# A decoder layer on one core: the part from the last attention pass on written out engine by engine, gate products of six chunks behind the passes, two buffers

## The edit

Seven passes stay in the Python loop, and everything from the eighth on is written out as a fixed order of instructions and waits for each engine, in which `cross_out`, normalisations and the feed-forward products of several chunks are interleaved. The gates of chunks 0 and 1 are still made in the passes; those of chunks 2 to 7 come behind them. The normalised chunks that wait for their gate are kept in buffers of their own (`x1nT_sets`). `on`, `yT`, `z_full`, `zT`, `x2n`, `x2nT`, `uT` and the small tiles of the norms have two buffers each, which lie in memory of weights that are no longer needed then. The 18 products of zeros behind the passes (6, 4 and 8) are gone. For the last chunk the context is multiplied by the Gram matrix of the weights (`cross_keys`, two float32 products) instead of the queries (six products).

```diff
+    IN_PASS = 2
...
-        x1nT = pair("x1nT", [P, KT, TOK])
+        x1nT_sets = [pair(f"x1nT{n}", [P, KT, TOK]) for n in range(4)]
...
+        on = sixth_of(0, TPC), sixth_of(1, TPC)
+        yT = sixth_of(2, KT), sixth_of(3, KT)
+        z_full = sixth_of(4, KT), sixth_of(5, KT)
...
 # TensorE, inside a pass
-                if i > 0 and not last:
+                gated = 0 < i <= IN_PASS
+                if gated:
                     pe.wait_ge(wag_lo, 2)
                     pe.wait_ge(q_sb, i + 2)
                     pe.wait_ge(x1nT_hi, i)
-                    cross_gate(i - 1, g_bank[0], (x1nT_lo, i))
...
+                    features(g_bank[0], wg, 0, x1nT_of(i - 1), w_ps, (x1nT_lo, i))
+                if i > IN_PASS:
+                    pe.wait_ge(q_sb, i + 2)
                     pe.wait_ge(x1nT_hi, i)
-                    cross_queries(i - 1, u_bank[0])
...
+                    cross_queries(i - 1, g_bank[0], (x1nT_lo, i))
+                attention_turn(o_bank, i)
...
 # TensorE, behind the passes
-            for i in range(NC):
+            for i in range(NC - 1):
                 attention(i)
...
+            features(u_bank[3], wg, 0, x1nT_of(2), w_ps)
+            attention_turn(g_bank[0])
+            features(u_bank[0], wg, 0, x1nT_of(3), w_ps)
...
+            pe.wait_ge(xf_sb, 1)
+            last_cross_scores()
+            cross_values(6, u_bank[0])
+            features(g_bank[1], wg, 0, x1nT_of(4), w_ps)
             pe.wait_ge(aT_sb, 1)
+            cross_out(0, o_bank)
+            cross_out(1, u_bank[1])
+            features(u_bank[3], wg, 0, x1nT_of(5), w_ps)
+            features(g_bank[0], wg, 0, x1nT_of(6), w_ps)
+            cross_out(2, c_bank)
+            pe.wait_ge(on_sb, 2)
+            turn(u_bank[2], on[0], yT_ps)
...
-                if not tail and turns is None:
-                    stay_awake(8)
...
-            stay_awake(6)
...
-            stay_awake(4)
-            second(1, True, False, None, False)
-            second(2, True, True, True, True)
-            with pe.Fori(3, NC - 2) as j:
-                second(j, True, True, True, True)
-            second(NC - 2, True, True, True, False)
-            second(NC - 1, True, True, False, False)
-            second(NC, True, False, False, False)
+            pe.wait_ge(x2na_sb, 3)
+            turn(u_bank[3], x2n[1], x2nT_ps)
+            features(u_bank[0], wup, 0, x2nT[0], up_ps, (x2nT_lo, 3))
+            pe.wait_ge(moe_sb, 4)
+            tokens([(u_bank[1], 0), (g_bank[0], 0)], x2nT[0], wex, D + E, 0, ex_ps)
+            tokens(both(g_bank[1]), zT[0], wo, D, 0, z_ps, (zTp_lo, 3))
+            pe.wait_ge(uT_lo, 3)
+            features(u_bank[0], wup, 0, x2nT[1], up_ps, (x2nT_lo, 4))
...
+            tokens(both(c_bank), uT[1], wdn, D, 0, dn_ps, (uT_lo, 8))
```

More of the change, by code:

```diff
@@ L196, in halves, with gate, z_lo @@
             return bank[:, 0:n].rearrange("p (k n) -> p k n", k=KT)
[L198 to L222, removed]
+        def gate(engine, c, k, done):
+            engine.tensor_tensor(z_full[c % 2][:, k, :], yT[c % 2][:, k, :], wT_all[:, k, c, :],
+                                 ALU.mult).then_inc(done, 1)
+        def z_lo(engine, c, done):
+            engine.tensor_tensor(zT[c % 2][1], z_full[c % 2], zT[c % 2][0].bitcast(F32),
+                                 ALU.subtract).then_inc(done, 1)
+        VALUE_ORDER = (0, 1, 2, 3, 4, 5, 7, 6)
         O_BANKS = (o_bank, g_bank[1])
         WAKE = 26
-        EX_BANKS = (s_bank[1], g_bank[0])
         block = ctx.enter_context(nc.Block())
@@ L266, in _ @@
                 spread_values(c)
-            with sp.Fori(0, NC - 1) as c:
+            for c in range(NC - 1):
                 sp.wait_ge(out_sb, c + 1)
@@ L365, in scale_and_shift, with norm3 @@
                 pool.tensor_tensor(shift[:, :], neg_mean[:, :], rs[:, :], ALU.mult).then_inc(sh, 1)
[L367 to L374, removed]
+            def norm3(c):
+                scale_and_shift(c, norm_o, nm3, pe3, ps3, sh3, gn_eps)
@@ L386, in add_moe @@
                                    ALU.add).then_inc(out_sb, 1)
+            norm2(6)
+            norm2(7)
+            pool.wait_ge(ag3, 2)
             norm3(0)
-            norm3(1, 1)
-            gate(pool, 0, 0)
-            z_lo(0)
+            pool.wait_ge(ag3, 4)
+            norm3(1)
+            pool.wait_ge(ag3, 6)
             norm3(2)
-            z_lo(1)
-            norm4(0)
-            norm4(1)
[L396 to L406, removed]
+            pool.wait_ge(ag3, 8)
+            norm3(3)
+            pool.wait_ge(ag3, 10)
+            norm3(4)
+            pool.wait_ge(yT_sb, 5)
+            gate(pool, 2, 0, z0p_sb)
+            pool.wait_ge(ag4, 2)
+            norm4(0)
+            pool.wait_ge(ag3, 12)
+            norm3(5)
+            pool.wait_ge(zTd_lo, 2)
+            pool.wait_ge(zT_hi, 3)
@@ new lines, in _ @@
+            z_lo(pool, 2, zTp_lo)
+            pool.wait_ge(zT_hi, 4)
+            z_lo(pool, 3, zTp_lo)
+            pool.wait_ge(ag4, 4)
+            norm4(1)
+            pool.wait_ge(yT_sb, 9)
+            pool.wait_ge(zTp_lo, 1)
+            gate(pool, 4, 0, z0p_sb)
+            pool.wait_ge(ag4, 6)
+            norm4(2)
+            pool.wait_ge(ag3, 14)
+            norm3(6)
+            pool.wait_ge(ag4, 8)
+            norm4(3)
+            pool.wait_ge(dn_sb, 1)
+            pool.wait_ge(moe_sb, 2)
@@ new lines, in _ @@
+            add_moe(0)
+            pool.wait_ge(zT_hi, 5)
+            z_lo(pool, 4, zTp_lo)
+            pool.wait_ge(moe_sb, 4)
+            pool.wait_ge(dn_sb, 2)
+            add_moe(1)
+            pool.wait_ge(ag3, 16)
+            norm3(7)
+            pool.wait_ge(zT_hi, 7)
+            z_lo(pool, 6, zTp_lo)
+            pool.wait_ge(ag4, 10)
+            norm4(4)
+            pool.wait_ge(dn_sb, 3)
+            pool.wait_ge(moe_sb, 6)
+            add_moe(2)
+            pool.wait_ge(ag4, 12)
@@ new lines, in _ @@
+            norm4(5)
+            pool.wait_ge(moe_sb, 8)
+            pool.wait_ge(dn_sb, 4)
+            add_moe(3)
+            pool.wait_ge(ag4, 14)
+            norm4(6)
+            pool.wait_ge(moe_sb, 10)
+            pool.wait_ge(dn_sb, 5)
+            add_moe(4)
+            pool.wait_ge(ag4, 16)
+            norm4(7)
+            pool.wait_ge(dn_sb, 6)
+            pool.wait_ge(moe_sb, 12)
+            add_moe(5)
+            pool.wait_ge(dn_sb, 7)
+            pool.wait_ge(moe_sb, 14)
@@ L408, in _ @@
+            add_moe(6)
         @block.scalar
@@ new lines, in exp_out, with moe_out @@
+            def exp_out(c):
+                act.activation(esec[c % 2][:, :], ldiff[c % 2][:, :], ACT.Exp).then_inc(es_sb, 1)
+            def moe_out(c, banks):
+                for t, bank in enumerate(banks):
+                    act.activation(moe[:, t, :], bank[:, 0:D], ACT.Copy,
+                                   scale=rw[c % 2][:, t:t + 1]).then_inc(moe_sb, 1)
+            act.wait_ge(kp_ps, 1)
+            copy_out(g_bank[0], kT[:, :, :], kp_sb)
+            exps(NC - 1, 0)
+            exps(NC - 1, 1)
@@ new lines, in _ @@
+            probsT_out(NC - 1, 0)
+            act.wait_ge(vx_ps, 1)
+            copy_out(o_bank, v_all[:, 0, :, :], va_sb)
+            exps(NC - 1, 2)
+            probsT_out(NC - 1, 1)
+            exps(NC - 1, 3)
+            probsT_out(NC - 1, 2)
+            probsT_out(NC - 1, 3)
+            act.wait_ge(vx_ps, 4)
+            copy_out(o_bank, v_all[:, 3, :, :], va_sb)
+            act.wait_ge(x1nT_ps, 7)
+            copy_out(u_bank[2], x1nT_of(6)[0], x1nT_hi)
+            act.wait_ge(w_ps, 3)
@@ new lines, in _ @@
+            act.activation(x1nT_of(7)[0], x1nT_full, ACT.Copy).then_inc(x1nT_hi, 1)
+            act.wait_ge(vx_ps, 8)
+            copy_out(u_bank[0], v_all[:, 6, :, :], va_sb)
+            act.wait_ge(w_ps, 5)
+            gate_out(4, g_bank[1])
+            act.wait_ge(w_ps, 6)
+            gate_out(5, u_bank[3])
+            act.wait_ge(sh3, 1)
+            on_out(0, o_bank)
+            act.wait_ge(w_ps, 7)
+            gate_out(6, g_bank[0])
+            act.wait_ge(sh3, 2)
+            on_out(1, u_bank[1])
@@ new lines, in _ @@
+            act.wait_ge(yT_ps, 1)
+            y_out(0, 0, u_bank[2])
+            y_out(0, 1, u_bank[2])
+            act.wait_ge(z1_sb, 1)
+            z_hi(0)
+            act.wait_ge(sh3, 3)
+            on_out(2, c_bank)
+            act.wait_ge(yT_ps, 2)
+            y_out(1, 0, u_bank[2])
+            y_out(1, 1, u_bank[2])
+            gate_out(7, u_bank[0])
+            act.wait_ge(sh3, 4)
+            on_out(3, o_bank)
+            act.wait_ge(yT_ps, 3)
+            y_out(2, 0, u_bank[2])
@@ new lines, in _ @@
+            y_out(2, 1, u_bank[2])
+            act.wait_ge(sh3, 5)
+            on_out(4, g_bank[0])
+            act.wait_ge(z1_sb, 2)
+            z_hi(1)
+            act.wait_ge(z1_sb, 3)
+            act.wait_ge(z0p_sb, 1)
+            z_hi(2)
+            act.wait_ge(yT_ps, 4)
```

(344 more changed lines are left out.)

753 lines of the change are left out of this document (319 added, 434 removed).

## The computation

```python
x = x + attn(layernorm(x))                 # 16 heads of 16, causal windows of 64 tokens
x = x + xattn(layernorm(x), ctx)           # 2 heads of 128
x = x + ffn(layernorm(x))

# xattn (k = v = ctx):
Q, K, V = xh @ Wh, kh @ Wh, vh @ Wh
scores  = einsum('bshe,bthe->bhst', Q, K) / sqrt(hd)
A = maximum(abs((scores * Dn).sum(axis=0)), 1.0)        # summed over ALL sequences
O = einsum('hst,bthe->bshe', A, V)
Y = groupnorm(O) * gamma + beta                         # mean and variance over 256 features
return (relu(x @ wg) * Y) @ wo                          # relu(x @ wg) is "the gate"

# ffn:
shared = relu(x @ W_up.T) @ W_down.T
rw     = softmax(top_2(x @ W_gate.T))
return shared + rw.sum(-1) * (x @ W_expert)
```

## Baseline

| what | value |
| --- | --- |
| time, median of 3 runs | 230.0 us (228.83 to 230.3) |
| the profiled execution's own time | 230.22 us |
| its span in the profile | 228.0 us |
| PE busy | 206.9 us (91%) |
| DVE busy | 163.2 us (72%) |
| ACT busy | 135.0 us (59%) |
| POOL busy | 97.4 us (43%) |
| share of PE in the chain that ended last | 77% |
| DMA, mean over the span | 61 GB/s |

### One profiled run, no edit

How to read it: one execution, slowest core, us unless ns; L and a number is a source line. 1 busy time by engine, 2 the same in 40 slices (tenths; PEclk the granted TensorE clock), 3 DMA queues, 4 the chain that set the end, 5 groups by cost and what they waited for, 6 DMA issues and landing times.

```text
span 228.0 us, 6345 instructions
## 1 busy us (share of the span) xinstructions
PE 206.9 (91%) x2437; PEld 193.7 (85%) x2437; DVE 163.2 (72%) x403; ACT 135.0 (59%) x266; POOL 97.4 (43%) x173
## 2 busy tenths in 40 slices
PE   8498888999999999999999969876799999998973
PEld 5396777999999999999998969875699999998962
DVE  1426759779779687798593864436788998898964
ACT  2343864857848848669487572423565676767340
POOL 1979559256083191463010010105832764584240
PEclk9859999999999999999999999999999999999999
DMA  6941776120121202201211100000000101110112
GB/s 213 378 143 41 232 227 217 38 55 19 30 52 30 53 19 46 55 19 32 52 35 39 29 0 3 0 0 0 3 1 0 49 0 46 46 40 6 49 46 92
DMA packets 13641, 13.86 MB, mean 61 GB/s; under 512 B 1840, under 2 KB 11952, under 8 KB 13488
## 3 DMA queue, kind: packets, MB, share of 16 engines
q1 hardware_dynamic: 13328, 12.78, 19.3%
q10 hardware_dynamic: 288, 0.73, 0.9%
HBM read 7.34 MB, written 2.10 MB: 41 GB/s over the span
## 4 chain that ended last, share of the span: by engine, by line
PE 77%; DVE 7%; POOL 4%; issue 3%; DMA 3%; ACT 2%; DVEq 1%; SPq 0%; POOLq 0%; ACTq 0%
PE g_bank L905 15%; PE g_bank L919 14%; PE u_bank L891 6%; PE u_bank L905 6%; PE u_bank L953 5%; PE o_bank L967 4%; PE c_bank L919 4%; PE u_bank L919 4%; PE u_bank L944 3%; PE g_bank L967 3%; PE c_bank L995 3%; DMA wqkv_raw<-in_w_qkv_dram 3%; PE o_bank L1138 2%; DVE rowmax L654 2%; PE g_bank L985 2%
## 5 line engine op out<-in xcount | busy, mean ns | idle before, releaser
L286 POOL TENSOR_TENSOR ve<-mv,ln_eps 128x2 f32<-128x2 f32 x16 | 3.2, 197 | 79.9 <-DVE mv L634 79.9
L437 ACT ACTIVATE probs<-probs 128x512 f32<-128x512 f32 x32 | 20.2, 630 | 17.5 <-DVE probs L656 17.3
L654 DVE TENSOR_REDUCE rowmax<-u_bank 128x8 f32<-128x512 f32 x32 | 21.7, 677 | 2.8 <-PE u_bank L944 2.8
L656 DVE TENSOR_TENSOR probs<-u_bank,rowmax 128x512 f32<-128x512 f32 x32 | 22.1, 692 | 1.1
L445 ACT ACTIVATE probsT<-u_bank 128x512 f32<-128x512 f32 x32 | 18.4, 596 | 6.2 <-PE u_bank L953 6.2
L953 PE MATMUL u_bank<-first_sb,probs 128*128 128x128 f32 x128 | 18.5, 275 | 2.2 <-ACT probs L437 2.2
L296 POOL TENSOR_SCALAR hn<-x_all,mv,rs 128x256 f32<-128x256 f32 x16 | 19.5, 1227 | 0.8
L953 PEld LDWEIGHTS u_bank<-first_sb,probs 128*128 128x128 f32 x128 | 14.4, 141 | 3.2 <-ACT probs L437 2.9
L631 DVE BATCH_NORM_STATS2 bn<-x_all 128x6 f32<-128x256 f32 x32 | 12.0, 416 | 4.9 <-DMA x_all<-in_x_dram 4.1
L441 ACT ACTIVATE u_bank<-mask_full 128x512 f32<-128x512 f32 x28 | 15.2, 621 | 0.0
L905 PE MATMUL g_bank<-hT_hi,wqkv_hi 128*128 128x256 f32 x64 | 12.4, 320 | 0.8 <-DVE wqkv_lo L728 0.8
(11 more groups left out here) (229 smaller groups left out, 633.1 us busy)
## 6 DMA issues: line engine op xcount, KB each, us to landing
v_pairs<-v_tok SPq DMA_DIRECT2D x32, 68.0 KB, 2.1
v_all<-in_ctx_dram SPq DMA_DIRECT2D x1, 2048.0 KB, 11.3
k_two<-kT SPq DMA_DIRECT2D x56, 32.0 KB, 2.0
out_dram<-x_all SPq DMA_DIRECT2D x7, 256.0 KB, 2.1
x_all<-in_x_dram SPq DMA_DIRECT2D x1, 1536.0 KB, 11.6
w_raw<-in_weights_dram SPq DMA_DIRECT2D x1, 1032.0 KB, 5.5
wqkv_raw<-in_w_qkv_dram SPq DMA_DIRECT2D x1, 768.0 KB, 7.0
const_sb<-in_const_dram ACTq DMA_DIRECT2D x1, 642.0 KB, 6.0
```

The source lines that it names most:

```text
L437: act.activation(p[:, :, :, :], p[:, :, :, :], ACT.Exp, scale=ATT_SCALE).then_inc(exp_sb, 1)
L654: dve.tensor_reduce(rowmax[:, j, :], bank, AX_X, ALU.max).then_inc(max_sb, 1)
L656: dve.tensor_tensor(probs[j][:, :, :, :].rearrange("p u h k -> p (u h) k"), bank, rowmax[:, j, :].unsqueeze(2).broadcast_to([P, TPC * KT * ...
```

## Timing with the edit

The kernel now needs 6.5% less time.

| | before | after |
| --- | --- | --- |
| time, median of 10 runs each | 229.91 us (228.73 to 231.41) | 215.35 us (214.12 to 215.83) |
| ratio after / before, 95% interval | | 0.9355 (0.9323 to 0.9387) |
| the profiled execution's own time, and its span | 230.22 us, 228.0 us | 215.54 us, 213.8 us |
| PE busy | 206.9 us (91%) | 201.8 us (94%) |
| DVE / ACT / POOL busy | 163.2 / 135.0 / 97.4 us | 159.6 / 134.9 / 98.2 us |

The stretches of the kernel after: one pass without a gate, the part behind the passes in two pieces, and what follows TensorE's last product. Columns as in the earlier trace rows: length, busy us of PE, PEld (weight loads), DVE, ACT and POOL, then the granted clock.

A forecast was written before the change was run, and what follows sets the result against it. TensorE was taken to set the pace; of a stock of about 10.9 us (9.0 us idle, 1.9 us zeros) some 8 us would go, the moved gates cancelling out, giving 222.0 us, between 218.5 and 226.8 us.

The forecast's parts named there:

- a pass without a gate: Attention passes relieved of their gate: predicted to take 13.8 us instead of 15.32 us, with VectorE 88% busy.
- the last drain: From 222.7 us to the span's end at 228.0, last chunk weighed, added and stored: 5.3 us, predicted to stay.
- the stretch of the hardware loop: Between 172 and 210 us: predicted unable to shrink much, as VectorE is already busy 34.0 of 38 us.
- the stock: Behind the passes: 9.0 us of TensorE idle time plus 1.9 us of zeros, about 10.9 us; three quarters, 8 us, to go.
- the moving of the gates: Four gate products, 1.53 us each: 6.1 us leave the passes and return as fill work behind them.
- The zeros: 18 filler products of zeros, 1.9 us in all, counted as part of the time to be won.
- The rival: VectorE's chain holds lightened passes at 15.3 us, gates add 6.1 us, only 3.6 us closes: 232.5 us; chance of slower 0.08.

## Afterwards

### Why the kernel became faster by more than forecast

**The main cause.** TensorE sets the pace, and in the kernel before it waited behind the attention passes: its stream is in order, and between two steps of one chunk it held too little work of other chunks. With products of several chunks between such steps every wait is covered: its idle time from the last pass's scores to its last product fell from 9.1 us to none. With the hardware loops unrolled and the gates moved, but the old order of chunks kept, the kernel took 225.44 us; the full change takes 215.35 us. So the order, together with the second buffers and the new share-out among the engines, is worth some 10 of the 14.6 us; how much each of these three would give alone is not shown. Writing out the old loops alone gave 2.5 us (228.20 us), some 1.9 us at a like granted clock; 1.4 us of TensorE's waits for VectorE, which GpSimd had held up, went with it. Moving four gates alone gave some 3 us (227.40 us, 0.986 of the time before), and putting them back into the passes of the full change cost 2.3 us (217.84 us).

**What held.** The forecast said that TensorE bounds the kernel, that it loses time from 122 to 172 us and at the end, that a pass without a gate takes 13.8 us, and that the last drain stays. A gate-less pass took 13.94 us with TensorE full, and VectorE, 12.07 us busy of it, didn't hold it back; from TensorE's last product to the end the trace has 3.9 us before and after. It also said that the stretch of the hardware loop, from 172 to 210 us, can't shrink much, as VectorE was busy 34.0 of its 38 us. There was little to win there: TensorE's matmuls covered 37.94 us and its weight loads 36.68 us. That VectorE would have been the limit is not shown.

**The step that failed: the size of the stock.** The forecast counted as time to be won 9.0 us of TensorE's idle time and 1.9 us of products of zeros, 10.9 us in all, and let three quarters of it go, 8 us. Both the stock and the share were too small. All of the 10.9 us went. And the stock was larger: the same products took a further 3.6 us less, mostly waits that the trace draws as busy matmuls, and 0.4 us came from the queries of the last two chunks, mainly as two float32 products (four instructions) replaced the last chunk's six. The forecast put the moving of the gates at nothing, 6.1 us out of the passes and 6.1 us back in behind them; they cost 6.2 us behind the passes (with what the other products of their helper took more), 0.8 us above the 5.45 us that the passes and the start gave back. The sum is 9.1 + 1.9 + 3.6 + 0.4 - 0.8 = 14.2 us, the difference of the spans.

**Where the larger stock could be read.** The forecast's rows on the kernel before, busy times by stretch, had a second column for TensorE, the weight loads, and the forecast read only the first. From 122 to 172 us weight loads cover 39.77 of 50 us where matmuls cover 43.37: 10.2 instead of 6.6 us are open, from 172 to 210 us 1.3 instead of 0.1 us, and from 210 to 222.7 us 2.9 instead of 2.4 us. Not every such gap is a wait: in a pass in which matmuls left no idle time, weight loads were open for 0.6 of 15.32 us. After the change they are open for 1.9 us of the first 50 us behind the passes and for 0.2 us of the next 39.9 us. The Trainium skill, Perfetto Trace Analysis, section Identifying the Most-Contended Engine, advises to judge how close TensorE is to its peak by the busy share of its weight loads (and by the share of its peak arithmetic that it reaches), not by that of its matmuls, which are pipelined. As to the weight loads the trace agrees: behind the seventh pass their gaps fell by 12.4 us and those of the matmuls by 9.1 us, where 12.7 us (9.1 + 3.6) were won.

**The zeros.** The forecast counted 18 products of zeros as time to be won. Taking them out alone changed nothing (0.9999 of the time before); TensorE's idle time grew by 1.4 us instead. Their 1.9 us were part of the same waits and came free where other work filled these, not by the removal.

**The rival** that VectorE's chain would hold the lightened passes at 15.3 us and the time would rise to 232.5 us didn't come about. Four passes without a gate took 55.7 us in the trace where they had taken 61.3 us.

### What to carry to other kernels

Where the engine that sets the pace waits in order on chains of one chunk, count its waits from start to start of its instructions, or by its weight loads: idle time between drawn matmuls leaves out every wait that is shorter than a matmul's tail, here 3.6 of some 15 us. Where independent chunks are enough to cover each wait, all of it can go and not only a share: here all 9.1 us of idle time went. Moved work is worth what it fills: with the waits closed by other chunks, the four gates were worth 2.3 us more, not the 6 us that they take.

### What the runs showed of the hardware

**VectorE held by GpSimd.** In the kernel before, the profile puts two waits of TensorE behind the hardware loop (0.71 and 0.98 us) down to "issue", that is, to nothing that it shows. They were waits for VectorE, which makes the normalised chunk `x2n` that TensorE then transposes. VectorE and then GpSimd, in the timeline (start us, us, instruction):

```profile
209.39 1.38 DVE L773 TENSOR_SCALAR x2n<-x_all,mv_x,rs_x 128x256 f32<-128x256 f32 x1
...
216.48 1.28 DVE L794 TENSOR_TENSOR ldiff<-top 128x2 f32<-128x2 f32 x1
```

```profile
209.15 1.47 POOL L385 TENSOR_TENSOR x_all<-x_all,moe 128x512 f32<-128x512 f32 x1
...
216.47 1.27 POOL L385 TENSOR_TENSOR x_all<-x_all,moe 128x512 f32<-128x512 f32 x1
```

`x2n` takes 0.41 us elsewhere (median of its line), and the other one, on two elements per partition, 0.16 us. Here they end 0.15 and 0.02 us after GpSimd does (210.62 and 217.74 us), and TensorE's transposition of `x2n` begins at 210.87 and, with `x2n` now late behind the second one, at 218.19 us. In the kernel before with its hardware loops unrolled VectorE came first, at 209.02 us against GpSimd's 209.12 us, and took 0.41 us:

```profile
209.02 0.41 DVE L773 TENSOR_SCALAR x2n<-x_all,mv_x,rs_x 128x256 f32<-128x256 f32 x1
```

The Trainium skill, SBUF — State Buffer, section Who interferes with whom, says that VectorE contends with GpSimd for a shared pair of ports when it runs in a two-port mode, or when both its inputs lie in SBUF and GpSimd reads SBUF; that whoever issues first has the pair for the whole instruction; and that issue order decides who is blocked. The trace agrees as to VectorE: 1.38 us when GpSimd was first, 0.41 us when VectorE was. The other traces repeat it: without the zeros and with only the gates moved, both with the loops, `x2n` took 1.37 us there; with the loops unrolled and the gates moved, 0.41 us. In the loop the subtraction of two elements per partition (`ldiff`) takes 0.57 us in each of four turns, ending within 0.02 us of GpSimd's product for z. After the change the longest such hold is 1.24 us (`eden`, at 174.56 us), and TensorE shows no wait there.

**A lower TensorE clock for a short stretch.** In the kernel before with its loops unrolled, the granted clock was 0.68 on average from 155 to 160 us, in which TensorE first waited 1.2 and 0.6 us (the stretch: length, busy us of PE, PEld, DVE, ACT and POOL, then the granted clock):

```profile
155.00:160.00 5.00, 3.83 (x15) 2.93 (x16) 2.45 (x5) 3.10 (x7) 2.88 (x4) 0.68 0.00 0
```

Four products of `cross_out` in that stretch:

```profile
157.73 1.91 PE L1138 MATMUL o_bank<-v_all,aT 128*128 128x256 f32 x4
```

The same four products took 1.03 us at a granted clock of 1.00 in the kernel before. The trace of the kernel with the loops unrolled and the gates moved has 0.69 in the same stretch; those of the kernel before, of the one without zeros and of the one with only the gates moved, with the same two waits, keep 1.00. After the change the clock stays at 1.00 from 20 us on. What decides it isn't settled by one trace of each.
